# Padding rows stored block by block during routing, tile places computed first, third expert's weights issued behind the first rows

**Profiler page.** How to read it: one execution, slowest core, us unless ns; L and a number is a source line. 1 busy time by engine, 2 the same in 40 slices (tenths; PEclk the granted TensorE clock), 3 DMA queues, 4 the chain that set the end, 5 groups by cost and what they waited for, 6 DMA issues and landing times.

```text
span 934.4 us, 23154 instructions
## 1 busy us (share of the span) xinstructions
PE 827.2 (89%) x6879; PEld 726.3 (78%) x6880; DVE 671.4 (72%) x1561; ACT 442.4 (47%) x1167; POOL 348.4 (37%) x403
## 2 busy tenths in 40 slices
PE   4799899888989898989509999999999999999995
PEld 4566666666666676667309999999999999999995
DVE  2468888888888888887745686768677685775953
ACT  1476666666766666666304333333333324333330
POOL 5124443443344434434210242525234243253342
PEclk9799999999999999999758999999999999999998
DMA  6401111111111111111170252534325243223232
GB/s 231 177 19 59 47 49 49 58 46 54 44 58 46 58 41 58 52 52 42 42 256 2 48 138 48 134 50 129 54 43 139 46 112 67 38 40 50 40 43 32
DMA packets 53190, 65.14 MB, mean 70 GB/s; under 512 B 5826, under 2 KB 48660, under 8 KB 53012
## 3 DMA queue, kind: packets, MB, share of 16 engines
q1 hardware_dynamic: 28820, 35.02, 11.5%
q0 software_dynamic: 13440, 18.36, 11.3%
q10 hardware_dynamic: 10880, 11.14, 4.3%
HBM read 39.47 MB, written 25.03 MB: 69 GB/s over the span
## 4 chain that ended last, share of the span: by engine, by line
PE 39%; DVE 36%; issue 16%; DVEq 3%; DMA 2%; ACT 2%; SPq 1%; POOL 0%; ACTq 0%; POOLq 0%
PE p_a L1146 17%; PE p_cum L1146 8%; DVE w_hi L917 5%; DVE acts_r L1110 5%; PE p_gz L1146 4%; PE p_qk L1146 4%; PE p_v L1146 4%; DVE w_parts L946 2%; PE p_qk L1165 1%; DVE st L849 1%; DVE host_o L929 1%; DVE x L974 1%; DVE st_x L849 1%; DVE st_o L1029 1%; PE p_a L1316 1%
## 5 line engine op out<-in xcount | busy, mean ns | idle before, releaser
L655 POOL DMA_INDIRECT out_dram<-host_n,tok x72 | 121.5, 1688 | 299.7 <-DVE host_n L1130 285.5
L1146 PE MATMUL p_a<-w_hi_r,acts_r 128*128 x1152 | 211.2, 282 | 5.3 <-DVE host_n L1130 5.3
L1146 PEld LDWEIGHTS p_a<-w_hi_r,acts_r 128*128 128x128 f32 x1152 | 179.1, 188 | 6.6 <-issue 6.5
L1146 PE MATMUL p_a<-w_lo_r,acts_r 128*128 x576 | 161.9, 281 | 0.0
L1110 DVE CAST acts_r<-acts 128x2048 fp32r<-128x2048 f32 x36 | 74.0, 2057 | 64.3 <-ACT acts L798 64.3
L807 ACT ACTIVATE x_host<-p_a,mods 128x256 f32<-128x256 f32 x72 | 36.7, 561 | 175.6 <-PE p_a L1316 168.4
L1146 PEld LDWEIGHTS p_a<-w_lo_r,acts_r 128*128 128x128 f32 x576 | 108.5, 188 | 0.0
L609 POOL TENSOR_TENSOR ln_host<-w_parts,gam 128x256 f32<-128x256 f32 x32 | 23.1, 721 | 187.7 <-DVE w_parts L964 187.7
L1112 DVE TENSOR_TENSOR acts_r<-acts,acts_r 128x2048 fp32r<-128x2048 f32 x36 | 82.5, 2293 | 1.2
L634 POOL DMA_INDIRECT expert_rows<-rows,pos x64 | 63.7, 996 | 49.7 <-issue 32.4
L917 DVE TENSOR_TENSOR w_hi<-p_a,upto 128x1024 f32<-128x1024 f32 x64 | 75.2, 1217 | 3.2 <-PE p_a L1146 3.0
(11 more groups left out here) (214 smaller groups left out, 1825.4 us busy)
## 6 DMA issues: line engine op xcount, KB each, us to landing
w<-in_L_ffn_W_dram SPq DMA_DIRECT2D x16, 1024.0 KB, 7.5
ln_host<-expert_rows ACTq DMA_DIRECT2D x36, 272.0 KB, 3.3
host_x<-in_L_attn_x_dram SPq DMA_DIRECT2D x64, 128.0 KB, 2.1
out_dram<-x SPq DMA_DIRECT2D x32, 128.0 KB, 1.7
acts<-in_L_wmod_dram SPq DMA_DIRECT2D x1, 1536.0 KB, 6.7
out_dram<-host_n,tok POOLq DMA_INDIRECT x72, 4.1
expert_rows<-pad_rows ACTq DMA_DIRECT2D x4, 272.0 KB, 3.7
expert_rows<-pad_rows SPq DMA_DIRECT2D x4, 272.0 KB, 4.4
```

The costliest lines, as they stand in the source:

```text
L655: nc.gpsimd.indirect_dma_start(out=out, out_offset=bass.IndirectOffsetOnAxis(ap=tok[u][:, h:h + 1], axis=0), in_=y_out[u][:, h, :], in_off ...
L1146: return nc.tensor.matmul(dst, lhsT, rhs, start=start, stop=stop, skip_group_check=True)
```

**Old kernel.**

| what | value |
|---|---|
| median of 3 runs | 936.38 us (936.37 to 936.99) |
| profiled execution | 936.14 us, span 934.4 us |
| TensorE busy | 827.2 us, 89% of the span |
| VectorE busy | 671.4 us, 72% |
| ScalarE busy | 442.4 us, 47% |
| GpSimd busy | 348.4 us, 37% |
| DMA | 65.14 MB, mean 70 GB/s |

**Computes.**

```python
x = x + ga * attn(layernorm(x) * (1 + ca) + sa, ...)      # scan over 4096 tokens, 16 heads of 16
h = layernorm(x) * (1 + cb) + sb
scores = h @ Wr + br                                       # 8 experts
_, top_idx = top_k(scores, 2)
w = softmax(where(mask, scores, -inf))
y = gelu(einsum('td,edp->etp', h, W1) + b1)                # P = 1024
y = einsum('etp,epd->etd', y, W2) + b2
x = x + gb * einsum('te,etd->td', w, y)
```

**Change tried.** In each step of the first stage SyncE now stores 128 padding rows into each of the 8 regions (chunk s of the walk covers rows 128 s to 128 s + 127 of every region), and two more such blocks before the walk cover rows 4096 to 4351. The scatters of a chunk wait for the block store of that chunk. The stores at the end are gone, with `tab_p` and its semaphore. VectorE computes the row number of each tile in fewer instructions and ahead of the other tables, and has a semaphore for it; ScalarE issues the first four row loads after it, the scatters and the first two block stores, and waits for the other tables only behind these loads. SyncE waits for the four row loads before it issues the weights of the third expert.

```diff
-        def store_pads(eng, e):
-
-            first = eng.value_load(tab_p[0:1, e:e + 1], min_val=e * REGION, max_val=e * REGION + T)
-            eng.dma_start(scratch[bass.ds(first, W), :].rearrange("(h p) c -> p h c", p=P),
-                          pad_rows[:]).then_inc(pads_stored, 16)
+        def prefill(eng, block, h, sm):
+
+            eng.dma_start(scratch.rearrange("(e r) c -> r e c", r=REGION)[bass.ds(block * P, P), :, :],
+                          pad_rows[:, h, :].unsqueeze(1).to_broadcast([P, E, ROW])).then_inc(sm, 16)
...
             load(out[T:T + W, :].rearrange("(h p) c -> p h c", p=P), pad_rows[:, :, 0:D], pads_stored)
+            for h in range(HALVES):
+                prefill(sp, NC + h, h, pads_stored)
...
+                if back:
+                    if isinstance(s, int):
+                        after(sp, prefilled[u], 16 * (s // 2))
+                    else:
+                        sp.wait_ge(prefilled[u], (s - u) * 8)
+                    prefill(sp, s, u, prefilled[u])
...
-            sp.wait_ge(pad_places_ready, 1)
-
-            for e in range(0, E, 2):
-                store_pads(sp, e)
+            for k in range(4):
+                sp.wait_ge(xs_loaded[k], 16)
...
-                    wait_apart(pool, (id_ready, r + 1), (pos_ready, r + 1))
+                    wait_apart(pool, (id_ready, r + 1), (pos_ready, r + 1),
+                               (prefilled[u], 16 * (r // 2 + 1) if isinstance(r, int) else (r - u) * 8 + 16))
...
-            act_e.wait_ge(pad_places_ready, 1)
-            for e in range(1, E, 2):
-                store_pads(act_e, e)
-            act_e.wait_ge(tables_ready, 1)
-            act_e.wait_ge(pads_stored, 16 * (E + 1))
+            act_e.wait_ge(places_ready, 1)
+            act_e.wait_ge(pads_stored, 16 * (HALVES + 1))
             for u in range(2):
                 act_e.wait_ge(rows_sent[u], 16 * TOP * NC // 2)
             for i in range(4):
                 rows_of(i, i)
+            act_e.wait_ge(tables_ready, 1)
...
-            V.tensor_copy(tab_p[:], base[:]).then_inc(pad_places_ready, 1)
...
+            setup.mark(V.tensor_scalar(skips[:], n_tiles[:], -float(W), float(REGION), ALU.mult, ALU.add))
             setup.then(V.tensor_tensor_scan(ends[:], one_e[:], n_tiles[:], 0.0, ALU.mult, ALU.add))
...
+            setup.then(V.tensor_tensor(past_n, past, skips[:].unsqueeze(1).to_broadcast([P, TILES, E]), ALU.mult))
+            setup.then(V.tensor_reduce(tile_r[:], past_n, AX_X, ALU.add))
+            V.tensor_tensor(tab_r[:], tile_r[:], it_place[:], ALU.add).then_inc(places_ready, 1)
+
             setup.then(V.tensor_reduce(tile_e[:], past, AX_X, ALU.add))
-            setup.then(V.tensor_tensor(past_n, past, n_tiles[:].unsqueeze(1).to_broadcast([P, TILES, E]), ALU.mult))
-            setup.then(V.tensor_reduce(tile_s[:], past_n, AX_X, ALU.add))
-
-            setup.then(V.tensor_tensor(tile_r[:], it_tile[:], tile_s[:], ALU.subtract))
-            setup.then(V.tensor_scalar(tile_r[:], tile_r[:], float(W), None, ALU.mult))
-            setup.then(V.scalar_tensor_tensor(out=tile_r[:], in0=tile_e[:], scalar=float(REGION), in1=tile_r[:],
-                                              op0=ALU.mult, op1=ALU.add))
...
-            V.tensor_copy(tab_r[:], tile_r[:]).then_inc(tables_ready, 1)
```

More of the change, by code:

```diff
@@ L245, in build @@
         it_tile = sb("it_tile", [P, TILES])
+        it_place = sb("it_place", [P, TILES])
+        skips = sb("skips", [P, E])
         past = w2_hi[:, KF * D + E * NW:KF * D + E * NW + TILES * E].rearrange("p (i e) -> p i e", e=E)
@@ L256, in build @@
         tab_l = sb("tab_l", [P, TILES], I32)
-        tab_p = sb("tab_p", [P, E], I32)
         tab_n = sb("tab_n", [P, 1], I32)
@@ L359, in build @@
         pads_stored = sem("pads_stored")
-        pad_places_ready = sem("pad_places_ready")
+        prefilled = [sem(f"prefilled{i}") for i in range(2)]
+        places_ready = sem("places_ready")
         tables_ready = sem("tables_ready")
@@ L579, in _ @@
             numbers(it_tile[:], [[1, TILES]], 0)
+            numbers(it_place[:], [[W, TILES]], 0)
             order.then(nc.gpsimd.memset(pad_rows[:], 0.0))
@@ L650, in tile_step @@
                                 pool.wait_ge(x1_stored[k], 16 * NC // 2)
-                            pool.wait_ge(pads_stored, 16 * (E + 1))
+                            pool.wait_ge(pads_stored, 16 * (HALVES + 1))
                         elif h == 0:
@@ L1065, in _ @@
             V.tensor_scalar(tab_o[:], tab_e[:], 1, None, ALU.bitwise_and)
-            V.tensor_copy(tab_l[:], tile_s[:])
-            V.tensor_copy(tab_r[:], tile_r[:]).then_inc(tables_ready, 1)
+            V.tensor_copy(tab_l[:], tile_s[:]).then_inc(tables_ready, 1)
             dve.wait_ge(w2_hi_made, 1)
```

**After the run.** The edit hardly moved the run time (-0.31%).

The changed kernel takes 932.96 us (median of 7 runs, 931.66 to 933.76) against 936.37 us for the kernel before beside it: the ratio is 0.9969 with a 95% interval of 0.9959 to 0.9979. That is 3.4 us less, and 8.4 us were forecast. The profiled execution took 933.68 us, with a span of 931.8 us.

A forecast was written before the change was run, and what follows sets the result against it. The transfer chain at the hand-over, where TensorE stands still, was taken as the bound: 5.5 us from earlier row loads plus 3 us from faster ones, about 8.5 us off 936.4, gives 928.0 us, range 924.5 to 933.0.

The forecast's parts named there:

- Pad stores off the chain: At the hand-over from routing to tiles, row loads go out near 477.5 us, 5.5 us earlier.
- The bound that the prediction named: At the hand-over, the last scatter, issued at 473.87 us and landing in 2.5 us, stays in the chain.
- Row load nearer to 3.3 than 6.55 us: At the hand-over, with weight loads behind it, a 272 KB row load gets faster, giving back another 3 us.
- The routing loop keeps its pace under 34 block stores: In the routing loop, block stores of some 3.2 us delay x by 3 to 4 us, fitting into 7.4 us.
- The feared case: In the routing loop, x arrives 1 us late in some 28 steps, kernel about 956 us; chance of slower 0.12.
- After it the expert stage has the same work and keeps this lead: In the expert stage, TensorE is full, so the lead of about 8.5 us stays.

The follow-up runs named there:

- before with the gap: The kernel before with 32 unused bytes ahead of x_host and nothing else changed: 939.37 us, ratio 1.0040.
- changed with the gap: The changed kernel with 32 unused bytes ahead of x_host: 931.55 us, ratio to before 0.9949.
- the tail blocks later: The changed kernel with 32 unused bytes ahead of x_host, storing rows 4096 to 4351 in the routing loop's third and fourth step: 938.51 us, ratio 1.0021.

**Why the prediction of 928 us was right at the hand-over and wrong on the expert stage.**

**Main cause.** The change shortens the hand-over from routing to the tiles by 9.3 us, from 18.12 to 8.84 us between the last routing result and the first transpose of rows. It also declares two tables ahead of `x_host` in SBUF and drops a smaller one, which moves that buffer by 160 bytes, and with it the 1728 matmuls of the first expert layer slow (three quarters of them from 279 to 282 ns in the mean, the rest from 287 to 289 ns), which takes 3.8 us of the lead back in the tile stage. With all buffers on their old addresses and the same instructions the kernel took 926.73 us, 8.9 us less than before; as changed it took 932.96 us, 3.4 us less than before, where 8.4 us less were forecast.

**Pad stores off the chain: right.** The prediction had the row loads issued near 477.5 us, 5.5 us earlier. The first went out at 480.55 us in a trace that ran 3.19 us late by then, so at 477.4 us on the clock of the trace before. The bound that the prediction named, the last scatter, is what the chain shows.

**Row load nearer to 3.3 than 6.55 us: right, in part for the reason given.** It took 2.96 us. The prediction gave this to the weights being behind the rows. For the first row load the new wait of SyncE isn't needed for that: with this wait taken out the weights still went out 1.5 us behind the first rows, which landed as soon after their issue as with it. The second row load then took 6.46 us, its transposes came 4.6 us after the first tile's, and the kernel took 1.4 us more (932.96 against 931.55 us, both with `x_host` moved by 32 unused bytes). The Trainium skill, "DMA: Bandwidth & Descriptors", section "Issuing engines are not separate DMA queues", holds that loads issued from different engines share one set of DMA engines. The traces agree: a row load issued by ScalarE took 6.55 us beside the weights issued by SyncE, and 2.96 us ahead of them.

**The routing loop keeps its pace under 34 block stores: right, with less room than was said.** A block store was priced at 3.2 us and lands 5.0 us after its issue in the median. x landed 4.4 us after its issue in place of 2.1 us, and 29 chunks lost 0.26 us together. The prediction set the delay against 7.4 us from the issue of x to its reader, and the load itself takes 2.1 us of these: in one step before, the second half of x landed at 406.57 us for a reader at 411.29 us, 4.7 us ahead; in the same step after, at 411.37 for 413.50 us, 2.1 us ahead. The feared case, x arriving late, came true as soon as a step had two block stores: two such steps took 3.5 and 3.9 us longer and the kernel 938.51 us, against 931.55 us with one store in each.

**"After it the expert stage has the same work and keeps this lead": this step failed.** The work was the same, and its pace was not. The lead shrank from 5.99 us at tile 0 to 2.16 us at tile 35. The prediction read the diff for instructions and waits and put its two declarations at nothing. That these addresses matter was shown from both sides: 32 unused bytes ahead of `x_host` in the kernel before cost 3.3 us (939.37 against 936.06 us), and putting the buffers back in the changed kernel kept the lead whole.

**A loss ahead of the hand-over, which the prediction put at nothing.** In the profiled execution the last routing result came 3.19 us later than in the one before, 1.98 us of it from the start-up. The block stores do not account for it: with all of them and all buffers on their old addresses it came 0.35 us later (471.97 against 471.62 us), and in a second trace of the kernel before, with nothing changed, 1.50 us later (473.12 us).

**What stays open.** From the changed kernel to the same one on old addresses the time fell by 932.96 - 926.73 = 6.2 us (against the runs of before beside each, -3.4 and -8.9 us, by 5.5 us), while the tile stage accounts for 3.83 + 0.68 = 4.5 us in the traces. The rest lies in the start-up and the last two chunks of the walk, where two traces of the kernel before already differ by 1.5 us; whether addresses have a part in it wasn't separated.

**What to carry to other kernels.**

Read the declarations of a diff as well as its instructions: a small new buffer moves all that are declared behind it, and where TensorE is full a buffer's address can cost what a schedule change gains: 32 unused bytes cost 3.3 us here, and the whole change gained 3.4 us on one layout and 8.9 us on another. Declare new buffers last, or keep a gap where one is dropped, and compare the mean duration of unedited matmul groups in both traces before blaming or praising the edit. Filler stores are free in a loop only as long as what queues behind them still lands in time; two in one step did not fit here.

**What the runs showed of the hardware.**

**The pace of these matmuls changed with the place of their moving operand in SBUF.** The distance between the starts of successive matmuls of one group, worked out as the mean over the first-layer groups of `p_cum`, `p_v` and `p_gz` from 560 to 900 us, at a granted clock of 1.00, with the fall-back from tile 0 to tile 35 against the trace before:

| x_host at byte | kernel | start to start | tile stage loses |
|---|---|---|---|
| 198208 | before | 116.1 ns | - |
| 198208 | changed, all buffers on old addresses | 116.1 ns | -0.7 us |
| 198208 | before, a second trace | 115.8 ns | -0.6 us |
| 198240 | before with the gap | 118.2 ns | 2.8 us |
| 198368 | changed | 120.2 ns | 3.8 us |
| 198400 | changed with the gap | 118.9 ns | 2.8 us |

The two other kernels with `x_host` at 198400 (the weights not held back, the tail blocks later) show 118.8 and 118.9 ns and lose 2.7 and 2.9 us. 198208 and 198400 are both multiples of 64 and differ by 2.8 ns, so that rule is out. Which property of the address counts, or whether it counts against the buffers read beside it, wasn't tried. The Trainium skill, "SBUF — State Buffer", section "Operand start alignment", says that an fp32 operand may start at any multiple of 4 bytes, as a matter of what is legal. All four addresses here satisfy it, and the runs show that legal starts can still differ by 4 ns a matmul. From tile 0 to tile 35 TensorE's starts took 5.1 us more in the four groups of the first layer in the changed kernel (1.6 us each in `p_cum` and `p_v`, 1.1 in `p_qk`, 0.8 in `p_gz`), and 1.3 us less in the transposes of the rows: 3.8 us in sum. The time of `p_gz` rose less than its matmuls slowed, as TensorE's idle time behind it, ahead of the second layer, shrank: from 3.5 to 2.4 us between 560 and 900 us.

**A VectorE instruction caught behind a GpSimd one.** In the start-up of the changed kernel a VectorE instruction on 2 numbers a partition took 1.25 us in place of 0.15 us. It started 0.04 us after a GpSimd tensor-tensor of 1.26 us and ended with it:

```profile
16.22 1.26 POOL L607 TENSOR_TENSOR w_lo_r<-w_lo,w_lo_r 128x512 fp32r<-128x512 f32 x1
16.26 1.25 DVE L882 TENSOR_SCALAR mods<-mods 128x2 f32<-128x2 f32 x1
```

The Trainium skill, "SBUF — State Buffer", section "SBUF: two separate sides", describes a pair of ports that GpSimd shares with a VectorE instruction that is in a 2-port mode or has two inputs in SBUF, and that whoever starts first holds for its whole instruction. These rows agree with it, if the instruction was in such a mode, which no run shows. With all buffers on their old addresses the same two instructions met the other way round: the VectorE one started at 16.27 us, 0.02 us ahead of the GpSimd one, and took 0.16 us. The wait isn't the change's doing: in the second trace of the kernel before the VectorE instruction ahead of it on the same buffer, of the same size, was caught in the same way and took 1.17 us. Beside a GpSimd cast that instruction was not held: in the first trace it started at 16.40 us, inside a cast of 15.98 to 16.58 us, and took 0.21 us.
